# Moving the scores to the end of the chunk, the softmax and its folding two steps later, and holding the mix's weights once

### What is the reference?

```python
e = jnp.stack([tbl_f[ids[:, f]] for f in range(33)], axis=1)      # 2048 x 33 x 128, f32
row, col = np.triu_indices(33, k=1)                                # 528 pairs
inner = x[:, row] * x[:, col]                                      # x is e
fm = relu(einsum('bpd,ad->bpa', inner, attn_W) + attn_b)
scores = einsum('ba,bpa->bp', gnn_feature, fm)
attn = softmax(scores, axis=1)
attn_output = einsum('bp,bpd->bd', attn, inner) * 100.0
z = concatenate([gnn_feature, attn_output], axis=1)
h = maximum(concatenate([z, r_gnn_feature], axis=1) @ W_top1 + b_top1, 0)
y = maximum(h @ W_top2 + b_top2, 0) @ W_top3
```

### What does the change do?

The scores of chunk n-1 are summed after all four steps of chunk n, where they stood between the second and the third. Since they are then read later, `high` holds 8 steps, where it held 6, and ACT's second wait on `scored` goes. The signs are placed after the last product of a chunk, where it was the first. In chunk 1 of a tile `find_max` follows the third product and the two exponentials stand before ACT's second and third step, where it was the first product and the first and second step; `fold` stands behind the first step of chunk 2, where it was the last step of chunk 1. `w_rows` is held once and not in two parities, and its loading waits until PE has done all mixes of the tile before.

```diff
-HIGH_STEPS = 3 * R // 2
+HIGH_STEPS = 2 * R
 def high_slot(k, j):
-    return R // 2 * k + j if j < R // 2 else R // 2 + j
+    return R * k + j
...
-        w_rows = sb("w_rows", [P, 2, R * CHUNKS, ROWS])
+        w_rows = sb("w_rows", [P, R * CHUNKS, ROWS])
...
-            def turn_weights(t, parity):
+            def turn_weights(t):
                 sp.wait_ge(folded_ready, t + 1)
...
-                sp.wait_ge(mix_ready, 2 + CHUNKS * max(t - 1, 0))
+                sp.wait_ge(mix_ready, 2 + CHUNKS * t)
...
                     elif pair == 0 and j == 0:
                         act.wait_ge(scored, n + 1)
-                    elif pair == 0 and j == R // 2:
-                        act.wait_ge(scored, n + 2)
...
-                    if n % CHUNKS == 1 and n > 1 and j < 2:
-                        exp(n // CHUNKS - 1, j)
+                    if n % CHUNKS == 1 and n > 1 and 0 < j < 3:
+                        exp(n // CHUNKS - 1, j - 1)
                     relu(R * n + j, n, n % 2, j)
...
                         multiply(STEPS * t + m, m, parity, j)
-                        if j == 0:
+                        if j == R - 1:
                             place_signs(n, k)
-                        if softmax and k == 1 and j == 0:
+                        if softmax and k == 1 and j == 2:
                             find_max(t - 1)
...
-                        if softmax and k == 1 and j == 3:
+                        if weights and k == 0 and j == 0:
                             fold(t - 1)
...
                 two_chunks(t, parity, 0, mixes[0], softmax=later)
-                two_chunks(t, parity, 2, mixes[1])
+                two_chunks(t, parity, 2, mixes[1], weights=later)
...
                     turn(n + TURN_AHEAD, 0, wave_slot(n, GUESTS_AT, 0))
+                hide(n, 2)
+                hide(n, 3)
                 if n % CHUNKS == 1:
                     positive(pe, exp_ready, 2 * (n // CHUNKS))
                 if n > 0:
                     score(n - 1, 1 - n % 2, first=n % CHUNKS == 1)
-                hide(n, 2)
-                hide(n, 3)
```

More of the change, by code:

```diff
@@ L338, in turn_weights @@
                 sp.wait_ge(w_stored, 16 * (t + 1))
-                sp.wait_ge(mix_ready, 2 + CHUNKS * max(t - 1, 0))
+                sp.wait_ge(mix_ready, 2 + CHUNKS * t)
                 for q in range(Q):
                     at = FM * (q % PER_ROWS)
-                    sp.dma_start(w_rows[FM * q:FM * (q + 1), parity, :, at:at + FM],
+                    sp.dma_start(w_rows[FM * q:FM * (q + 1), :, at:at + FM],
                                  w_dram[bass.ds(t, 1)].rearrange("one (rc q) i k -> q i (one rc) k", q=Q)[q]
@@ L377, in _ @@
                 if t > 0 and c == 1:
-                    turn_weights(t - 1, (t - 1) % 2)
+                    turn_weights(t - 1)
             sp.wait_ge(l1_stored, 16)
@@ L386, in _ @@
                 load_l1(blk)
-            turn_weights(TILES - 1, 1)
+            turn_weights(TILES - 1)
             for u in range(ALL_CHUNKS - CHUNKS, ALL_CHUNKS):
@@ L667, in finish_mix, with two_chunks @@
                 dve.tensor_reduce(out, mixed[:], AX.X, ALU.add).then_inc(ao_ready, 2)
-            def two_chunks(t, parity, c, mixes, softmax=False):
+            def two_chunks(t, parity, c, mixes, softmax=False, weights=False):
                 for k in range(2):
@@ L745, in mix @@
             def mix(u, bank):
-                t, parity, c, k = u // CHUNKS, u // CHUNKS % 2, u % CHUNKS, u % 2
+                t, c, k = u // CHUNKS, u % CHUNKS, u % 2
                 pe.wait_ge(w_loaded, 16 * R * (t + 1))
@@ L754, in mix @@
                             last = pe.matmul(by_pair(bank[0], bank[1] + h, k, r)[dims], x_mix[k][rows, r, dims],
-                                             w_rows[rows, parity, CHUNKS * r + c, :], start=True, stop=True)
+                                             w_rows[rows, CHUNKS * r + c, :], start=True, stop=True)
                 last.then_inc(mix_ready, 1)
```

### What did one profiled run look like?

The page is one execution under the profiler, slowest core; times in us unless marked ns, Lnnn a source line. Parts: engine busy times, 40 slices in busy tenths (PEclk is TensorE's granted clock), DMA queues, the critical chain, the costliest instruction groups (busy, mean ns, idle before and its releaser), DMA issues.

```text
span 2233.6 us, 94322 instructions
## 1 busy us (share of the span) xinstructions
PE 2224.7 (100%) x41972; PEld 1324.2 (59%) x41972; DVE 2136.0 (96%) x1987; ACT 1728.1 (77%) x2381; POOL 1050.6 (47%) x536
## 2 busy tenths in 40 slices
PE   9999999999999999999999999999999999999999
PEld 5555565565665655555655655656556555555654
DVE  7899999999999999999999999999999999999994
ACT  7777877877877777877877877777777778778773
POOL 8855444645545536445545436435356344445000
PEclk9999999999999999999999999999999999999999
DMA  5212121121211212122121211212122121211103
GB/s 176 59 41 63 56 69 44 52 73 44 72 47 56 72 38 73 53 58 60 51 59 59 69 41 55 75 40 77 50 55 66 49 61 57 68 44 53 51 31 95
DMA packets 125727, 134.67 MB, mean 60 GB/s; under 512 B 79732, under 2 KB 80388, under 8 KB 124676
## 3 DMA queue, kind: packets, MB, share of 16 engines
q1 hardware_dynamic: 108420, 93.96, 14.3%
q0 software_dynamic: 16896, 34.64, 6.1%
HBM read 83.44 MB, written 45.10 MB: 58 GB/s over the span
## 4 chain that ended last, share of the span: by engine, by line
PE 99%; DMA 0%; ACT 0%; DVE 0%; issue 0%; SPq 0%; POOL 0%; DVEq 0%; POOLq 0%
PE raw L785 82%; PE scores L801 10%; PE raw L754 3%; PE raw L736 2%; PE raw L877 1%; PE raw L873 0%; PE raw L843 0%; PE scores L843 0%; PE raw L848 0%; DMA weights_scratch<-folded 0%; DMA x_mix<-x_scratch 0%; ACT high L450 0%; DVE products L597 0%; PE scores L754 0%; SPq L343 0%
## 5 line engine op out<-in xcount | busy, mean ns | idle before, releaser
L785 PE MATMUL raw<-products,attn_wt 128*32 128x264 f32 x32768 | 1846.7, 386 | 0.8 <-ACT high L450 0.5
L785 PEld LDWEIGHTS raw<-products,attn_wt 128*32 128x32 f32 x32768 | 1071.4, 110 | 752.2 <-issue 3.8
L399 POOL DMA_INDIRECT x_turn<-in_tables,ids_sb x512 | 1023.4, 1999 | 801.3 <-PE raw L736 656.4
L597 DVE TENSOR_TENSOR products<-xt 128x2112 f32<-128x2112 f32 x512 | 1203.3, 2350 | 2.5 <-issue 2.5
L450 ACT ACTIVATE low<-raw,small_sb 128x528 f32<-128x528 f32 x1024 | 718.9, 702 | 291.4 <-PE raw L785 258.4
L450 ACT ACTIVATE high<-raw,g_shift,g_size 128x528 f32<-128x528 f32 x1024 | 811.8, 793 | 141.5 <-PE raw L785 45.1
L616 DVE SCALAR_TENSOR_TENSOR high<-low,g_low,high 128x528 f32<-128x528 f32 x1024 | 741.2, 761 | 31.8 <-ACT high L450 30.4
L801 PE MATMUL scores<-high,sign_col 128*32 128x264 f32 x3840 | 238.8, 388 | 0.0
L801 PEld LDWEIGHTS scores<-high,sign_col 128*32 128x32 f32 x3840 | 118.7, 110 | 81.4 <-issue 0.8
L399 POOL DMA_INDIRECT x_last<-in_tables,ids_sb x16 | 21.6, 1349 | 215.9 <-PE raw L736 215.3
L667 DVE TENSOR_REDUCE ao<-mixed 128x1024 f32 (+1 forms) x64 | 78.2, 1222 | 8.6 <-DVE mixed L663 1.0
(11 more groups left out here) (58 smaller groups left out, 228.2 us busy)
## 6 DMA issues: line engine op xcount, KB each, us to landing
x_scratch<-x_turn SPq DMA_DIRECT2D x128, 256.0 KB, 3.4
x_mix<-x_scratch SPq DMA_DIRECT2D x128, 256.0 KB
x_turn<-in_tables,ids_sb POOLq DMA_INDIRECT x512, 4.5
weights_scratch<-folded SPq DMA_DIRECT2D x16, 512.0 KB, 2.8
w_rows<-weights_scratch SPq DMA_DIRECT2D x64, 128.0 KB, 3.6
layer_scratch<-xt SPq DMA_DIRECT2D x1, 3072.0 KB, 13.4
high<-layer_scratch SPq DMA_DIRECT2D x2, 1024.0 KB, 5.8
high<-in_gnn_t SPq DMA_DIRECT2D x4, 256.0 KB, 5.6
```

The lines of the kernel that those rows point to most:

```text
L399: return pool.indirect_dma_start(out, None, table, bass.IndirectOffsetOnAxis(ap=ids_sb[:, at:at + 1], axis=0))
L597: dve.tensor_tensor(products[parity][:].rearrange("p (q s i) -> p q s i", q=Q, i=F), left, right, ALU.mult).then_inc(products_ready, 1)
L785: last = pe.matmul(raw[UNITS * q:UNITS * (q + 1), at_ring + c, 0:HALF], attn_wt[:, UNITS * w:UNITS * (w + 1)], products[j][:, at:at + HALF ...
```

### How fast was the old version?

| | |
|---|---|
| median of 3 runs | 2240.16 us (2239.91 to 2241.07) |
| the profiled execution's own time | 2235.47 us |
| its span | 2233.6 us |
| PE busy | 2224.7 us, 100% of the span |
| DVE busy | 2136.0 us, 96% |
| ACT busy | 1728.1 us, 77% |
| PE in the chain that ended last | 99% |
| PE, hidden values (L785) | 1846.7 us busy, 0.8 us idle before |
| PE, scores (L801) | 238.8 us busy, 0.0 us idle before |
| PE, mix (L754, into `raw`) | 71.0 us busy, 1.2 us idle before |
| mean DMA traffic | 60 GB/s |

### What did the forecast say?

The prediction took TensorE to bound the kernel and summed 2240 + 45 + 6 + 4 = 2295 us, put at 2292 as VectorE may reach the fold a little sooner. Its range was 2256 to 2312 us, 8 times in 10.

### What happened to the run time?

Slower: a run takes 1.8% more time than it did.

The changed kernel takes 2282.69 us (median of 4 runs, 2281.28 to 2283.78), against 2240.61 us for the kernel before in the runs made beside it (4 runs, 2239.91 to 2242.74). The ratio is 1.0184, with a 95% interval of 1.017 to 1.0199: slower by about 42 us. The profiled execution of the changed kernel took 2281.91 us, with a span of 2280.1 us; before, the span was 2233.6 us. The granted clock of TensorE was 1.0 of full speed in both. The spans lie 46.5 us apart and the medians 42, because the profiled execution of the kernel before was one of its short ones: of 13 further runs of it, six took 2235.1 to 2237.6 us with a mean granted clock of 1.0, and seven took 2239.7 to 2242.8 us with one of 0.998 or 0.999. Against runs with a clock like its own the changed kernel loses about 46 us.

A forecast was written before the change was run, and what follows sets the result against it.

The forecast's parts named there:

- The kernel is bound by TensorE: Whole kernel: TensorE runs almost without a break and keeps the same work, so the change can only open gaps.
- ScalarE's copies uncovered: Even chunks: scores no longer cover ScalarE's copies of the guests; 0.1 us in each of 60 chunks, 6 us.
- The folded weights arrive 3.8 us later: Chunk 2 of each tile: TensorE waits about 3 us for the folded weights, 15 times, 45 us.
- The later exponentials put ScalarE behind: Each tile: the exponential waits for a later maximum, ScalarE falls about 1.4 us behind; 0.3 us of TensorE, 4 us.
- The single buffer, the late odd scores, the signs and the slots of `high` are free: In the loop: the single buffer adds no wait, and late moves of scores, signs and `high` slots cost nothing.

### Why the prediction came near in its sum and missed in its steps

The kernel became slower by 42 us, from 2240.6 to 2282.7 us; 2292 had been forecast, with 2256 to 2312 as the range. The main cause of the measured outcome was a term that the forecast had held for small: in every even chunk TensorE waits for ScalarE's copies of the guests (the mix and the transposes, which sit in slots of the PSUM ring until they are copied out), since the scores no longer stand between them and the waves that need these slots. With the scores of the even chunks alone back in their middle the kernel took 2259.7 us, though the fold of the weights stayed late; with the fold early in both kernels, moving them back took it from 2272.4 to 2242.9 us, 29.5 us.

- *The kernel is bound by TensorE, and the change can only open gaps.* Right. The matmuls are as many as before; the distance from mix to mix in the chain grew from 33.91 or 33.97 to 34.2 and 34.8 us, and the chain's share on other engines from 1% to 6%.
- *ScalarE's copies uncovered: 0.1 us in each of 60 even chunks, 6 us.* Here the size failed, and it is the largest miss: 33.5 us in the loop. The mechanism, that the scores had covered the copies, was right. Two things were missed. First, in chunks 2 and 6 the guests have a third slot, for the last field, and it is the slot of the very first wave after them; its copy stands behind the copy of the mix, so that the wave starts about 0.75 us late (the waits for that copy sum to 23.2 us in 31 chunks). Without the last field's transposes and copies the kernel took 2266.6 us, 16.1 us less. Second, chunks 0 and 4 lose 0.31 us each, not 0.1: the third wave is due 3.5 us after the mix began, and the forecast had reckoned 3.7; and its own figures, a copy done after 3.9 us and a slot wanted after 3.7, gave 0.2 and not the 0.1 that it put into the sum. Before, 1.78 us of scores (0.89 in chunk 6) stood between the transposes and the first wave and covered both.
- *The folded weights arrive 3.8 us later, and TensorE waits about 3 us for them in each tile, 45 us.* The delay was about right and the slack was not. With only the fold put back, it ended 11.8 us ahead of the mix in chunk 2; late, it ends 8.1 us ahead of one that needn't wait; in the kernel before it was 11.1. With the fold alone put back the kernel took 2272.4 us, so this term is 10.3 us. The forecast took the slack from one tile, where the loads were issued 4.94 us after the store of the folded weights, and found 0 to 1 us; there the last load did land just 0.1 us ahead of the mix. Over the 16 tiles of the kernel before the time from the store to the first load is 2.6 to 4.9 us, half of them below 2.7, and that tile was the slowest of all. In the other tiles of the loop the last load landed 1.1 to 3.1 us ahead of the mix. A fold about 3 us nearer to the mix then costs 0 in some tiles and 2.6 in one, 0.7 us on average.
- *The later exponentials put ScalarE behind and cost 0.3 us a tile, 4 us.* Wrong for the changed kernel: with the fold early, the chunk with the exponentials is no longer than the others (34.23 us from mix to mix, against 34.23 without them). ScalarE waited for the maximum once, for 1.6 us. With the scores of the even chunks in the middle it waited 16 times, 11.9 us, and a loss of 0.44 us a tile appears.
- *The single buffer, the late odd scores, the signs and the slots of `high` are free.* Right as far as it shows: with the scores of the even chunks and the fold put back and all these left in, the kernel took 2242.9 us, a ratio of 1.0021, and the 6 us of that trace that are lost in the loop all lie in the chunk with the exponentials. They were not put back one by one.

So the sum of 55 us against 42 holds overestimates of 35 and 4 us and an underestimate of 28 that largely cancel. That the time fell in the range is owed to this as much as to the reasoning; the direction and the bound by TensorE were what it had right. The causes are also not additive to the microsecond: the late fold costs 10.3 us with the even scores at the end and 16.8 us with them in the middle (2259.7 against 2242.9). In the traces it is 10.1 and 18.3 us. About 4 of the 8 us between these lie at the loop's start, where the mix waited 2.0 us for a slow store and the clock then fell to half; in the other tiles the fold ends 7.9 us ahead of a mix that isn't late, against 8.1 in the changed kernel.

### What carries over to other kernels?

Work of a bound engine that needs nothing new is cover for whoever must catch up: before moving it, list every buffer that the next instructions need, each with the end of its copy, and set these against the time at which the engine would arrive. A buffer that comes in only every second round, as the third slot of the guests here, is easily overlooked. And read the slack of a transfer from all its occurrences, not from one: with a spread of 2.6 to 4.9 us in one and the same store, one row says little about what a delay of 3 us costs.

### What did the runs show of the hardware?

The store of the folded weights (512 KB to DRAM) took 2.6 us from issue to landing in its fastest tiles and 4.1 to 4.9 us in its slowest, in every one of the kernels, while ScalarE's copies of one shape and VectorE's products repeat within 0.1 us. What else was under way in the slow ones wasn't tried.

TensorE's granted clock fell to the lower level once behind a wait of 1.99 us ahead of a mix (with the even scores in the middle and the fold late: 0.50 from 199 to 202 us, 1.5 us lost) and once behind one of 2.52 us (without the last field's work: 0.50 from 473 to 476 us). Behind waits of 2.21 us (even scores in the middle) and 2.53 us (the changed kernel) it stayed at 1.0. What decides between the two wasn't tried.
